# Attention scores in four row groups without stacking copies, and one PSUM bank for the convolution

## The chip, the cores and the metric

The kernel runs on one core of one Trainium2 chip. The metric is device time in microseconds (us) of one launch. Before the change three runs took 1620.99, 1621.39 and 1627.68 us; the median is 1621.39 us.

The engines are PE (TensorE matmuls; PEld is its weight load), DVE (VectorE), ACT (ScalarE), POOL (GpSimd) and SP (SyncE, which here only issues DMAs). Each works through its own list of instructions in order, and semaphores tie the lists together. PSUM, where PE writes, has eight banks of 512 fp32 values per partition, and the kernel uses all eight, before and after.

## The reference, cut to what matters

```python
# x: (1, 64, 256, 256); attention over each of the 64 rows n, 8 heads of 32
q = (msa @ Wq + bq).reshape(B, N, L, H, Hd)      # k, v alike
scores = jnp.einsum('bnihd,bnjhd->bnhij', q, k) / jnp.sqrt(jnp.float32(Hd))
pb = jnp.transpose(pair @ Wpb + bpb, (0, 3, 1, 2))
attn = jax.nn.softmax(scores + pb[:, None], axis=-1)
attn_out = jnp.einsum('bnhij,bnjhd->bnihd', attn, v).reshape(B, N, L, D)
x = layernorm(msa + attn_out @ Wo + bo) * gamma + beta
# then three times, with filters hx, hy made by a small sine network:
k = jnp.einsum('ijk,imk->ijmk', hx, hy)[0]       # separable 2-D filter per channel
y = jnp.fft.irfft2(u_f * k_f, s=(512, 512))[..., :L, :L]
x = y + x * bias[:, None, None]                  # one of the 64 rows is one channel here
```

## The kernel before, in words

The 64 rows n of x are the 64 channels of the convolutions, so one loop over n (`over_channels`) carries a 256x256 image through attention, LayerNorm and three causal convolutions. The code calls n a channel. First a prologue makes the filters and the pair bias (`pair_chunk`, bound by loading pairT), which ends near 128 us. Then every engine runs its own `step(n)` for n from 0 to 65: the first three and the last four are written out, the others are a hardware loop. Within a step the order is written by hand as a list of calls. PE's list in step n mixes the attention of channel n, the end of the attention of n-1 and the convolutions of n-2.

**Scores.** Q and K are projected (`project_T`, L227, twelve matmuls 128x128 by 256), copied by ACT (L577, L584) and split by DVE into a high and a low float32r part (`split_high` L712, `split_low` L719: QKS). A head has 32 dimensions, so one head's Q and K occupy 32 partitions. DMAs on SP's queue (`stack`, L238, sixteen per channel in the loop) copy the parts into STACK, so that one contraction over 128 partitions adds the four products high-high, low-high, high-low and low-low of a head. `scores(n, h)` (L402) is then two matmuls 128x128 by 256 per head, in eight places of the step, into two banks in turn.

**Softmax and attention.** DVE adds the bias and takes the row maxima (`maxima`, L759), ACT takes exponentials (L602), DVE inverts the sums (L768), POOL scales (`normalise`, L903), PE transposes (L426, four per head), ACT or DVE copies the transposes out (L616, L774), PE multiplies by V (`attend`, L443, outputs in four column groups of 32) and by Wo (`project_out`, L455). DVE adds the residual (L793), and `statistics`, `centre`, `normalised` (L801 to L823) are the LayerNorm.

**Convolutions.** `conv(m, layer, 0)` multiplies the image by a Toeplitz matrix along one axis (L196, L198, fp32) into C_bank[0]; ACT copies the result out twice (`copy_u`, L630, L631), DVE forms its low part (`image_low`, L750); `conv(m, layer, 1)` (L206, L211) multiplies along the other axis into C_bank[1], and DVE makes the next image (`image`, L736). In `conv(m, layer, 1)` the wait for the low part stands inside, after the first three products.

What sets the order is each engine's written list; an engine whose next call isn't ready waits, with all that stands behind it:

```python
def stack(eng, k, c):
    wait(eng, s_done, 8 * (k - 1) + (2 * c + 2))
    eng.wait_ge(qks_step, 4 * k + 4)
...
    if h % 2 == 0:
        pe.wait_ge(stack_loaded[h // 2], 64 * n + 64)
```

Of the kernel before, what the change touches and what calls it, by code (L numbers as in the profile page):

```python
# [36 lines left out]
def build(nc, x, xT, pairT, w, wpb, bpb, bcol, brow, zT, w1, w2, fbias, decay, ident, cbias, out):  # L37
# [10 lines left out]
    with ExitStack() as ctx:  # L48
# [40 lines left out]
        STACK = sb("STACK", [P, 4, 2, Q, L], f32r)  # L89
# [27 lines left out]
        PAIR_BANKS = (T_bank, (A_bank[1], C_bank[1]))  # L117
# [26 lines left out]
        stack_loaded = [sem(f"stack_loaded{c}") for c in range(4)]  # L144
# [25 lines left out]
        def over_channels(eng, step):  # L170


            for n in range(3):
                step(n)
            with eng.Fori(3, N - 2) as n:
                step(n)
            for n in range(N - 2, N + 2):
                step(n)
# [23 lines left out]
        def split_toeplitz_product(psum, layer, low_ready, signal):  # L202
# [48 lines left out]
        def _(sp):  # L251
# [54 lines left out]
            stack(sp, 0, 2)  # L306
            stack(sp, 0, 3)
# [3 lines left out]

            def step(n):
                def next_toeplitz(layer):
                    if exists(n - 2) and exists(n - 1):
                        sp.wait_ge(c_done, 6 * (n - 2) + (2 * layer + 2))
                        load_toeplitz(sp, n - 1, layer)

                def next_stack(c):
                    if exists(n) and exists(n + 1):
                        stack(sp, n + 1, c)  # L320

                def next_xt():
                    if exists(n) and exists(n + 2):
                        sp.wait_ge(xts_ready, 2 * n + 4)
                        load_xt(n + 2)

                def next_x():
                    if exists(n - 1) and exists(n):
                        sp.wait_ge(res_done, n)
                        load_x(n)  # L330

                def store():
                    if exists(n - 2):
                        sp.wait_ge(x_ready, 3 * (n - 2) + 3)
                        sp.dma_start(out[bass.ds(n - 2, 1), :, :].rearrange("a (b p) d -> p (a b) d", p=P),
                                     OUT[:, :, :]).then_inc(out_stored, 16)

                next_xt()
                next_toeplitz(0)
                next_stack(0)  # L340
                next_toeplitz(1)
                next_stack(1)
                next_x()
                store()
                next_stack(2)
                next_stack(3)
                next_toeplitz(2)

            over_channels(sp, step)
# [4 lines left out]
        def _(pe):  # L354
# [36 lines left out]
            project_T(C_bank[0], 0, q_done)  # L391
            project_T(A_bank[0], 1, k_done)
            def scores(n, h):
                if not exists(n):
                    return
                if h % 2 == 0:
                    pe.wait_ge(stack_loaded[h // 2], 64 * n + 64)
                if isinstance(n, int) and n == 0 and h == 0:
                    pe.wait_ge(filt_step, 1 + 3 * 9 + LAYERS)
                wait(pe, max_done, 16 * n + (2 * h - 2))  # L400
                for b in range(B):
                    last = nc.tensor.matmul(S_bank[h % 2][:, b * L:(b + 1) * L],  # L402
                                            STACK[:, h // 2, 0, h % 2, b * P:(b + 1) * P],
                                            STACK[:, h // 2, 1, h % 2, :], start=True, stop=True)
                last.then_inc(s_done, 1)

            def values(n):
                if not exists(n):
                    return
                pe.wait_ge(k_ready, 2 * n + 2)  # L410
                for t in range(B):
                    for i, (wp, xp) in enumerate(PARTS):
                        for k in range(B):
                            last = nc.tensor.matmul(A_bank[0][:, t * D:(t + 1) * D],
# [15 lines left out]
            def attend(n, q):  # L430
# [9 lines left out]
                for j in range(B):  # L440
                    for c in range(4):
                        h = 4 * q + c
                        last = nc.tensor.matmul(A_bank[1][32 * c:32 * c + 32, q * L:(q + 1) * L],  # L443
# [4 lines left out]
            def project_out(n):  # L448
# [3 lines left out]
                for b in range(B):  # L452
                    for i, (wp, ap) in enumerate(PARTS):
                        for k in range(Q):
                            last = nc.tensor.matmul(A_bank[1][:, b * D:(b + 1) * D],  # L455
# [4 lines left out]
            def next_q(k):  # L460
# [3 lines left out]
                wait(pe, u_low, 3 * (k - 3) + 1)  # L464
                project_T(C_bank[0], 0, q_done)

            def next_k(k):
# [3 lines left out]
                project_T(A_bank[0], 1, k_done)  # L471
# [536 lines left out]
```

## Time and profile before

| | before |
|---|---|
| median of three runs | 1621.39 us |
| profiled execution | 1615.15 us |
| its span, first to last instruction | 1613.4 us |
| mean granted TensorE clock over the span | 0.974 |

The span is what the rows below are measured in; the 1.75 us around it belong to the launch. A row of a timeline has the start in us from the span's start, the length in us, engine, line, operation, what is written and read, and a count of merged instructions; a note in brackets tells how long the engine was idle before it and what ended that. Matmuls are pipelined: a row's length includes the way of its last result, and from one row's start to the next row's start is what a block takes of PE. PE writes an fp32 matmul as two records.

### The profile page before, as it was taken

How to read it: one execution, taken by the hardware profiler on the slowest of the kernel's cores; microseconds unless marked ns; L12 is line 12 of the kernel's file. 1: busy time of each engine (PE TensorE's matmuls, PEld its weight loads, DVE VectorE, ACT ScalarE, POOL GpSimd, SP SyncE). 2: the span in 40 equal slices, each digit the busy share in tenths (PEclk: the TensorE clock that was granted, in tenths of full speed). 3: DMA queues.
4: the chain of work that ended last, by engine and by line, in shares of the span. 5: the costliest groups of instructions: out<-in, count | busy, mean ns of one | idle time of the engine just before them, and what ended most of it. 6: DMA issues, size and time to landing. Idle time of an engine off the chain costs nothing.

```text
span 1613.4 us, 46210 instructions
## 1 busy us (share of the span) xinstructions
PE 1432.4 (89%) x11952; PEld 1244.2 (77%) x11952; DVE 1182.7 (73%) x4129; ACT 1024.7 (64%) x3303; POOL 1049.4 (65%) x1733
## 2 busy tenths in 40 slices
PE   4645899999999998999999999999999999999986
PEld 1204788888888888888888888888888888888875
DVE  4204787778777887778777887778777887778774
ACT  1216667666666667666766667666766667666762
POOL 0003777677766776677777776677767777677763
PEclk8857999999999999999999999999999999999999
DMA  9797667776678777877777777877788777877773
GB/s 366 297 351 158 147 142 161 170 168 159 146 164 182 159 146 155 178 160 151 159 168 171 160 150 161 176 163 151 158 167 172 160 150 161 176 162 148 159 158 59
DMA packets 187239, 276.14 MB, mean 171 GB/s; under 512 B 24144, under 2 KB 126416, under 8 KB 185168
## 3 DMA queue, kind: packets, MB, share of 16 engines
q1 hardware_dynamic: 184672, 272.13, 74.4%
q10 hardware_dynamic: 2544, 3.74, 0.8%
q8 instruction: 11, 0.18, 0.0%
q14 instruction: 12, 0.10, 0.0%
HBM read 122.09 MB, written 19.46 MB: 88 GB/s over the span
## 4 chain that ended last, share of the span: by engine, by line
DMA 30%; SPq 27%; DVE 15%; PE 14%; issue 11%; DVEq 1%; ACT 1%; ACTq 0%; POOL 0%; POOLq 0%
DMA STACK<-QKS 25%; SPq L238 24%; DMA pair_sb<-in_pairT 5%; DVE QKS L719 5%; PE S_bank L402 3%; DVE PR L759 2%; SPq L245 2%; PE C_bank L206 2%; DVE QKS L712 2%; DVE PT L774 2%; PE T_bank L426 1%; PE C_bank L196 1%; DVE neg_max L759 1%; PE C_bank L227 1%; PE A_bank L227 1%
## 5 line engine op out<-in xcount | busy, mean ns | idle before, releaser
L903 POOL TENSOR_SCALAR PR<-PR,inv_sum 128x256 f32<-128x256 f32 x1024 | 545.1, 544 | 445.7 <-DVE inv_sum L768 443.2
L602 ACT ACTIVATE PR<-PR,neg_max 128x256 f32<-128x256 f32 x1024 | 513.3, 514 | 7.1 <-DVE neg_max L759 6.8
L759 DVE CUSTOM_DVE_ANT_0 PR<-S_bank,PB 128x256 f32<-128x256 f32 x1024 | 386.3, 417 | 115.3 <-DMA PB<-pb_dram 65.2
L616 ACT COPY PT<-T_bank 128x512 f32<-128x512 f32 x384 | 227.6, 593 | 168.9 <-PE T_bank L426 168.8
L402 PE MATMUL S_bank<-STACK 128*128 128x256 f32 x1024 | 236.6, 313 | 99.3 <-DMA STACK<-QKS 88.3
L426 PE MATMUL T_bank<-ident_sb,PR 128*128 128x128 f32 x2048 | 312.0, 275 | 5.2 <-POOL PR L903 5.2
L402 PEld LDWEIGHTS S_bank<-STACK 128*128 128x128 f32 x1024 | 156.0, 191 | 151.5 <-issue 105.2
L206 PE MATMUL C_bank<-TYS,US 128*128 128x256 f32 x1152 | 264.1, 318 | 3.7 <-ACT U L631 3.7
L426 PEld LDWEIGHTS T_bank<-ident_sb,PR 128*128 128x128 f32 x2048 | 234.4, 140 | 33.3 <-POOL PR L903 30.5
L196 PE MATMUL C_bank<-TP,X 128*128 128x256 f32 x768 | 232.9, 385 | 5.0 <-issue 4.1
L630 ACT CAST US<-C_bank 128x256 fp32r<-128x256 f32 x192 | 71.6, 373 | 255.8 <-PE C_bank L198 255.8
L602 ACT ACTIVATION_READ_ACCUMULATOR PR<-PR,neg_max 128x1 f32 x1024 | 206.0, 201 | 0.0
L736 DVE SCALAR_TENSOR_TENSOR X<-X,cbias_sb,C_bank 128x512 f32<-128x512 f32 x128 | 95.6, 747 | 116.9 <-PE C_bank L206 112.2
L206 PEld LDWEIGHTS C_bank<-TYS,US 128*128 128x128 f32 x1152 | 175.7, 190 | 5.4 <-ACT U L631 5.4
L198 PEld LDWEIGHTS C_bank<-TP,X 128*128 128x128 f32 x768 | 146.3, 191 | 20.2
L198 PE MATMUL C_bank<-TP,X 128*128 128x128 f32 x768 | 148.0, 274 | 0.0
L211 PE MATMUL C_bank<-TP,U 128*128 128x128 f32 x768 | 146.8, 272 | 0.0
L893 POOL TENSOR_TENSOR TYS<-TP,TYS 128x256 fp32r<-128x256 f32 x192 | 140.5, 732 | 0.3
L443 PE MATMUL A_bank<-PT,V 128*32 128x256 f32 x2048 | 137.1, 385 | 0.6 <-issue 0.6
L196 PEld LDWEIGHTS C_bank<-TP,X 128*128 128x128 f32 x768 | 116.4, 191 | 6.8 <-issue 5.9
L911 POOL TENSOR_TENSOR XR<-XR,brow_sb 128x256 f32<-128x256 f32 x128 | 118.8, 949 | 0.0
L211 PEld LDWEIGHTS C_bank<-TP,U 128*128 128x128 f32 x768 | 117.6, 188 | 0.0
(64 smaller groups left out, 2381.6 us busy)
## 6 DMA issues: line engine op xcount, KB each, us to landing
STACK<-QKS SPq DMA_DIRECT2D x1016, 128.0 KB, 4.1
TP<-filters_dram SPq DMA_DIRECT2D x192, 256.0 KB, 4.9
pair_sb<-in_pairT SPq DMA_DIRECT2D x16, 2048.0 KB, 10.1
XT<-in_xT SPq DMA_DIRECT2D x64, 256.0 KB, 5.1
XR<-in_x SPq DMA_DIRECT2D x64, 256.0 KB, 4.6
out<-OUT SPq DMA_DIRECT2D x64, 256.0 KB, 4.6
pb_dram<-pb_stage ACTq DMA_DIRECT2D x64, 32.0 KB
W<-in_w SPq DMA_DIRECT2D x4, 256.0 KB, 12.7
```

The lines of the kernel that those rows point to most:

```text
L196: nc.tensor.matmul(psum[:, cols], lhs[:, 0, m * P:(m + 1) * P], tile[:, ::-1], start=True, stop=False)
L198: last = nc.tensor.matmul(psum[:, m * L + P:(m + 1) * L], lhs[:, 1, m * P:(m + 1) * P], tile[:, :P - 1:-1], start=False, stop=True)
L206: return nc.tensor.matmul(psum[:, m * L:(m + 1) * L], US[:, up, m * P:(m + 1) * P], TYS[:, layer, tp, ::-1], start=start, stop=stop)
L211: nc.tensor.matmul(psum[:, m * L + P:(m + 1) * L], U[:, m * P:(m + 1) * P], TP[:, layer, 1, :P - 1:-1], start=False, stop=False)
L238: eng.dma_start(STACK[32 * g:32 * g + 32, c, :, :, :].bitcast(fp32), QKS[32 * c:32 * c + 32, parts, :, :].bitcast(fp32)).then_inc(stack_lo ...
L402: last = nc.tensor.matmul(S_bank[h % 2][:, b * L:(b + 1) * L], STACK[:, h // 2, 0, h % 2, b * P:(b + 1) * P], STACK[:, h // 2, 1, h % 2, : ...
L426: last = nc.tensor.transpose(T_bank[h % 2][:, j * L + b * P:j * L + (b + 1) * P], PR[:, h, b, j * P:(j + 1) * P], ident_sb[:, :])
L602: nc.scalar.activation(PR[:, h, b, :], PR[:, h, b, :], ACT.Exp, bias=neg_max[:, h, b:b + 1], scale=-1.0, accum_out=row_sum[:, h, b:b + 1]) ...
L616: nc.scalar.copy(PT[:, h, :, :], T_bank[h % 2][:, :]).then_inc((pt_even, pt_odd)[h % 2], 1)
L759: nc.vector.tensor_tensor_reduce(out=PR[:, h, b, :], in0=S_bank[h % 2][:, b * L:(b + 1) * L], in1=PB[:, h, b, :], scale=-1.0, scalar=3.0e3 ...
L893: nc.gpsimd.tensor_tensor(TYS[:, layer, 1, :], TP[:, layer, 1, :], TYS[:, layer, 0, :].bitcast(fp32), ALU.subtract).then_inc(tys_step[laye ...
L903: nc.gpsimd.tensor_scalar(PR[:, h, b, :], PR[:, h, b, :], inv_sum[:, h, b:b + 1], 1.0, ALU.mult, ALU.mult).then_inc(norm_done, 1)
```

## The change

Scores are computed from QKS itself. Head 4g+c has its 32 dimensions on partitions 32c to 32c+31 of column block g, so four heads of a group g use four row groups of the PE array, each with its own bank: `scores(n, g)` is 2 halves x 3 products x 4 heads = 24 matmuls of 32x128 by 256, twice a channel. The low-low product is dropped. STACK, `stack`, its DMAs and its four semaphores go; the columns of Wq and Wk are no longer permuted on the host.

The banks are dealt anew: four for scores (Q, K and V projections reuse three of these), two for transposes, one (A_bank) for attention and output projection, one (C_bank) for both sides of the convolution. So `conv(m, layer, 1)` now overwrites the bank that ACT and DVE read before, and waits for the low part ahead of its first matmul.

The lists of all five engines are written in a new order, in which the convolutions of a channel lie in the second and third step after its scores, and loop bounds, waits and prologue follow: `values(0)` and `next_q(1)` leave the prologue.

```diff
-        S_bank = [bank("S_bank0"), bank("S_bank1")]
+        S_bank = [bank(f"S_bank{c}") for c in range(4)]
...
-        A_bank = [bank("A_bank0"), bank("A_bank1")]
-        C_bank = [bank("C_bank0"), bank("C_bank1")]
...
+        A_bank = bank("A_bank")
+        C_bank = bank("C_bank")
+        Q_bank, K_bank, V_bank = S_bank[0], S_bank[1], S_bank[2]
...
-                if m == 0:
-                    nc.tensor.wait_ge(u_low, low_ready)
...
-        def stack(eng, k, c):
...
-            wait(eng, s_done, 8 * (k - 1) + (2 * c + 2))
-            eng.wait_ge(qks_step, 4 * k + 4)
-            for g, parts in enumerate((slice(0, 3, 2), slice(1, 3, 1), slice(0, 4, 3), slice(1, 4, 2))):
-                eng.dma_start(STACK[32 * g:32 * g + 32, c, :, :, :].bitcast(fp32),
-                              QKS[32 * c:32 * c + 32, parts, :, :].bitcast(fp32)).then_inc(stack_loaded[c], 16)
...
+                pe.wait_ge(qks_step, 4 * n + 4)
...
+                wait(pe, max_done, 16 * n + 8 * g)
...
+                for b in range(B):
+                    for i, (qp, kp) in enumerate(PARTS):
+                        for c in range(4):
+                            rows = slice(32 * c, 32 * c + 32)
+                            last = nc.tensor.matmul(S_bank[c][:, b * L:(b + 1) * L],
+                                                    QKS[rows, qp, g, b * P:(b + 1) * P], QKS[rows, 2 + kp, g, :],
+                                                    start=(i == 0), stop=(i == len(PARTS) - 1))
...
+                pe.wait_ge(max_done, 16 * n + 6)
...
-                wait(pe, u_low, 3 * (k - 3) + 1)
-                project_T(C_bank[0], 0, q_done)
+                wait(pe, max_done, 16 * (k - 1) + 10)
+                project_T(Q_bank, 0, q_done)
...
+                    pe.wait_ge(u_low, 3 * m + (layer + 1))
...
-                    split_toeplitz_product(C_bank[1], layer, 3 * m + (layer + 1), c_done)
...
+                    split_toeplitz_product(C_bank, layer, c_done)
...
+                project_out(n - 2)
+                if begins(n, 1):
+                    next_q(n)
+                conv(n - 3, 1, 1)
+                transposes(n - 1, 2)
+                transposes(n - 1, 3)
+                if begins(n, 1):
+                    next_k(n)
+                conv(n - 3, 2, 0)
+                transposes(n - 1, 4)
+                attend(n - 1, 0)
+                transposes(n - 1, 5)
+                conv(n - 3, 2, 1)
                 scores(n, 0)
...
                 transposes(n - 1, 6)
...
                 transposes(n - 1, 7)
                 conv(n - 2, 0, 0)
...
                 attend(n - 1, 1)
...
```

PE's list goes on with `values(n)`, `transposes(n, 0)`, `conv(n - 2, 0, 1)`, `transposes(n, 1)`, `scores(n, 1)`, `conv(n - 2, 1, 0)`, and then begins again. In the rows below S_bank, T_bank, A_bank, C_bank are the PSUM banks, PR the probabilities, PT their transposes, TP and TYS the Toeplitz tiles.

The first place is PE around the last layer's second side. Before, two matmuls of scores (L402) stand between most blocks:

```order
L196 MATMUL C_bank<-TP,X 128x256
L198 MATMUL C_bank<-TP,X 128x128
L196 MATMUL C_bank<-TP,X 128x256
L198 MATMUL C_bank<-TP,X 128x128
L227 MATMUL A_bank<-XTS,WS 128x256 x12
L402 MATMUL S_bank<-STACK 128x256 x2
L426 MATMUL T_bank<-ident_sb,PR 128x128 x4
L206 MATMUL C_bank<-TYS,US 128x256 x2
L211 MATMUL C_bank<-TP,U 128x128
L206 MATMUL C_bank<-TYS,US 128x256 x3
L211 MATMUL C_bank<-TP,U 128x128
L206 MATMUL C_bank<-TYS,US 128x256
```

After the change PE has, from the transposes of head 4 to those of heads 6 and 7:

```order
L419 MATMUL T_bank<-ident_sb,PR 128x128 x4
L436 MATMUL A_bank<-PT,V 32x256 x8
L419 MATMUL T_bank<-ident_sb,PR 128x128 x4
L209 MATMUL C_bank<-TYS,US 128x256 x2
L214 MATMUL C_bank<-TP,U 128x128
L209 MATMUL C_bank<-TYS,US 128x256 x3
L214 MATMUL C_bank<-TP,U 128x128
L209 MATMUL C_bank<-TYS,US 128x256
L394 MATMUL S_bank<-QKS 128x256 x24
L419 MATMUL T_bank<-ident_sb,PR 128x128 x8
```

The scores of four heads are now one block (L394), behind the last convolution of channel n-3, and whatever that convolution waits for holds them too.

The second place is DVE between `image(m, 1)` and `image_low(m, 2)`, which PE's last layer needs. Before:

```order
L736 SCALAR_TENSOR_TENSOR X<-X,cbias_sb,C_bank 128x512
L768 RECIPROCAL inv_sum<-row_sum 128x2
L712 CAST QKS<-QK 128x512
L719 TENSOR_TENSOR QKS<-QK,QKS 128x512
L793 TENSOR_TENSOR Y<-A_bank,XR 128x512
L768 RECIPROCAL inv_sum<-row_sum 128x2 x2
L801 BN_STATS stats<-Y 128x6 x2
L759 ISA PR,neg_max<-S_bank,PB 128x256
L759 ISA neg_max 128x1
L759 ISA PR,neg_max<-S_bank,PB 128x256
L759 ISA neg_max 128x1
L750 TENSOR_TENSOR US<-C_bank,US 128x256
```

After:

```order
L714 SCALAR_TENSOR_TENSOR X<-X,cbias_sb,C_bank 128x512
L771 TENSOR_TENSOR Y<-A_bank,XR 128x512
L746 RECIPROCAL inv_sum<-row_sum 128x2
L779 BN_STATS stats<-Y 128x6 x2
L690 CAST QKS<-QK 128x512
L697 TENSOR_TENSOR QKS<-QK,QKS 128x512
L746 RECIPROCAL inv_sum<-row_sum 128x2
L787 BN_AGGR mean_var<-stats 128x2 x2
L789 TENSOR_SCALAR var_eps<-mean_var 128x2
L791 SCALAR_TENSOR_TENSOR Y<-Y,mean_var,brow_sb 128x256 x2
L690 CAST QKS<-QK 128x512
L728 TENSOR_TENSOR US<-C_bank,US 128x256
```

Between the two the maxima of a head went out, and the whole of `centre` and the second cast of the splits came in.

## Rows read from the trace of the kernel before

**Rows 1.** Page: busy time of each engine, share of the span, instructions.

```profile
PE 1432.4 (89%) x11952; PEld 1244.2 (77%) x11952; DVE 1182.7 (73%) x4129; ACT 1024.7 (64%) x3303; POOL 1049.4 (65%) x1733
```

**Rows 2.** Waits: who waited for what, total us, times, longest.

```profile
PE S_bank L402 <- DMA STACK<-QKS: 88.3, 67, 2.5
```

**Rows 3.** One line (L793, the residual, once a channel): durations, first and last start.

```profile
L793 DVE TENSOR_TENSOR Y<-A_bank,XR x64: 677/692/693, 165.3 to 1590.1; 128x512 f32<-128x512 f32 x64
```

**Rows 4.** Windows, one channel: length, busy us of PE, PEld, DVE, ACT, POOL, clock.

```profile
800.60:823.20 22.60, 21.30 (x185) 19.13 (x183) 18.01 (x65) 15.50 (x52) 16.53 (x28) 1.00 0.77 162
```

**Rows 5.** Timeline of PE, the same channel.

```profile
800.62 1.66 PE L455 MATMUL A_bank<-WS,AO 128*128 128x256 f32 x12
802.12 0.59 PE L196 MATMUL C_bank<-TP,X 128*128 128x256 f32 x2
...
803.42 0.60 PE L426 MATMUL T_bank<-ident_sb,PR 128*128 128x128 f32 x4
803.95 1.07 PE L443 MATMUL A_bank<-PT,V 128*32 128x256 f32 x16
804.95 0.66 PE L426 MATMUL T_bank<-ident_sb,PR 128*128 128x128 f32 x4
805.37 0.48 PE L206 MATMUL C_bank<-TYS,US 128*128 128x256 f32 x2
...
806.79 0.50 PE L402 MATMUL S_bank<-STACK 128*128 128x256 f32 x2
807.13 1.58 PE L414 MATMUL A_bank<-WS,XTS 128*128 128x256 f32 x12
...
812.40 0.49 PE L402 MATMUL S_bank<-STACK 128*128 128x256 f32 x2 [1.27 <-DMA STACK<-QKS]
...
814.17 1.58 PE L227 MATMUL C_bank<-XTS,WS 128*128 128x256 f32 x12
815.59 0.40 PE L206 MATMUL C_bank<-TYS,US 128*128 128x256 f32 x2
...
816.74 0.40 PE L402 MATMUL S_bank<-STACK 128*128 128x256 f32 x2
...
822.63 0.40 PE L402 MATMUL S_bank<-STACK 128*128 128x256 f32 x2
822.87 0.60 PE L426 MATMUL T_bank<-ident_sb,PR 128*128 128x128 f32 x4
823.23 1.66 PE L455 MATMUL A_bank<-WS,AO 128*128 128x256 f32 x12
```

**Rows 6.** Timeline of PE, prologue: the filter network, two row groups of 64.

```profile
49.60 1.51 PE L365 MATMUL S_bank<-hid,w_sb 64*64 64x256 f32 x12
```

**Rows 7.** Timeline of DVE, the channel of rows 5.

```profile
800.35 0.75 DVE L736 SCALAR_TENSOR_TENSOR X<-X,cbias_sb,C_bank 128x512 f32<-128x512 f32 x1
...
801.09 0.40 DVE L712 CAST QKS<-QK 128x512 fp32r<-128x512 f32 x1
801.53 0.77 DVE L719 TENSOR_TENSOR QKS<-QK,QKS 128x512 fp32r<-128x512 f32 x1
802.31 0.69 DVE L793 TENSOR_TENSOR Y<-A_bank,XR 128x512 f32<-128x512 f32 x1
802.92 0.22 DVE L768 RECIPROCAL inv_sum<-row_sum 128x2 f32<-128x2 f32 x2
803.06 0.73 DVE L801 BATCH_NORM_STATS2 stats<-Y 128x6 f32<-128x256 f32 x2
...
804.38 0.42 DVE L750 TENSOR_TENSOR US<-C_bank,US 128x256 fp32r<-128x256 f32 x1
804.72 0.24 DVE L809 BATCH_NORM_AGGREGATE mean_var<-stats 128x2 f32<-128x6 f32 x2
...
805.35 1.41 DVE L813 SCALAR_TENSOR_TENSOR Y<-Y,mean_var,brow_sb 128x256 f32<-128x256 f32 x2
...
817.05 0.75 DVE L736 SCALAR_TENSOR_TENSOR X<-X,cbias_sb,C_bank 128x512 f32<-128x512 f32 x1 [1.75 <-PE C_bank L206]
```

More of the change, by code:

```diff
@@ L168, in exists, with begins, over_channels @@
             return not isinstance(channel, int) or 0 <= channel < N
-        def over_channels(eng, step):
-            for n in range(3):
+        def begins(channel, first):
+            return exists(channel) and not (isinstance(channel, int) and channel < first)
+        def over_channels(eng, step, ahead, behind):
+            for n in range(-ahead, behind + 1):
                 step(n)
-            with eng.Fori(3, N - 2) as n:
+            with eng.Fori(behind + 1, N - ahead) as n:
                 step(n)
-            for n in range(N - 2, N + 2):
+            for n in range(N - ahead, N + behind):
                 step(n)
@@ L200, in toeplitz_product, with split_toeplitz_product @@
             last.then_inc(signal, 1)
-        def split_toeplitz_product(psum, layer, low_ready, signal):
+        def split_toeplitz_product(psum, layer, signal):
             def wide(m, up, tp, start=False, stop=False):
@@ L310, in _ @@
                 load_toeplitz(sp, 0, layer)
-            def step(n):
[L313 to L347, printed above, removed]
@@ L349, in _, with next_xt, next_toeplitz, next_x @@
-            over_channels(sp, step)
+            def next_xt(n):
+                sp.wait_ge(xts_ready, 2 * n)
+                load_xt(n)
+            def next_toeplitz(m, layer):
+                sp.wait_ge(c_done, 6 * (m - 1) + (2 * layer + 2))
+                load_toeplitz(sp, m, layer)
+            def next_x(n):
+                sp.wait_ge(res_done, n)
+                load_x(n)
+            def store(m):
+                if not exists(m):
+                    return
+                sp.wait_ge(x_ready, 3 * m + 3)
+                sp.dma_start(out[bass.ds(m, 1), :, :].rearrange("a (b p) d -> p (a b) d", p=P),
+                             OUT[:, :, :]).then_inc(out_stored, 16)
@@ L709, in split_high @@
                 if which == 0:
-                    for c in range(4):
-                        wait(dve, stack_loaded[c], 64 * n)
+                    wait(dve, s_done, 2 * n)
                 nc.vector.tensor_copy(QKS[:, 2 * which, :, :].rearrange(flat_ql),
@@ L856, in step @@
-                image_low(n - 2, 2)
-                centre(n - 1)
-                inverse(n, 7)
-                image(n - 2, 2)
-                normalised(n - 1)
-            over_channels(dve, step)
+                maxima(n - 3, 7)
+                inverse(n - 3, 4)
+                image(n - 5, 1)
+                residual(n - 4)
+                inverse(n - 3, 5)
+                statistics(n - 4)
+                if begins(n - 2, 1):
+                    split_high(n - 2, 0, q_ready)
+                if begins(n - 2, 1):
+                    split_low(n - 2, 0)
@@ new lines, in step @@
+                inverse(n - 3, 6)
+                centre(n - 4)
+                if begins(n - 2, 1):
+                    split_high(n - 2, 1, k_ready)
+                image_low(n - 5, 2)
+                if begins(n - 2, 1):
+                    split_low(n - 2, 1)
+                inverse(n - 3, 7)
+                normalised(n - 4)
+                image(n - 5, 2)
+                attention_low(n - 3, 0)
+                maxima(n - 2, 0)
+                copy_pt(n - 3, 7)
+                maxima(n - 2, 1)
@@ new lines, in step @@
+                maxima(n - 2, 2)
+                inverse(n - 2, 0)
+                image_low(n - 4, 0)
+                inverse(n - 2, 1)
+                maxima(n - 2, 3)
+                inverse(n - 2, 2)
+                image(n - 4, 0)
+                attention_low(n - 3, 1)
+                copy_pt(n - 2, 1)
+                inverse(n - 2, 3)
+                maxima(n - 2, 4)
+                maxima(n - 2, 5)
+                image_low(n - 4, 1)
+                maxima(n - 2, 6)
+            over_channels(dve, step, -2, 5)
```

242 lines of the change are left out of this document (98 added, 144 removed).

## The prediction

> **What bounds the kernel now.** I read the page first. PE is busy 89% of the span, the four others 64 to 77% [rows 1]. Then the period of the loop: the residual of LayerNorm starts once a channel, first at 165.3 and last at 1590.1 us, so 63 intervals take 1424.8 us, 22.62 us each [rows 3]. The loop is thus nearly all of the time, and what one period loses counts 63 times. A window of one period says how it is filled: PE 21.30 of 22.60 us, DVE 18.01, POOL 16.53, ACT 15.50, and the granted clock is 1.00, the 2.4 GHz level [rows 4]. PE has one wait worth a name: 1.27 us for a STACK copy, in front of the third pair of scores [rows 5]; over the run such waits sum to 88.3 us, 1.38 us a channel [rows 2]. So the loop is PE's list of matmuls plus one wait for a DMA. In PE's timeline the reader is to see the price of a block, taken from its start to the start of the next: a projection of twelve matmuls 1.42 (1.50 for the output projection), the fp32 side of a convolution 1.30, the other side 1.15, four transposes 0.36, attend 1.00 [rows 5].
>
> **What the change removes.** (1) The STACK copies. PE's wait goes: 1.27 us of the period shown. SP's other loads lose sixteen neighbours a channel; they were early enough before, I count nothing for them. (2) The eight pairs of scores, 0.34 us the first in rows 5 (806.79 to 807.13), 0.24 the last (822.63 to 822.87), 0.24 to 0.43 the eight, 2.47 us together.
>
> **What it adds.** 48 matmuls of 32x128 by 256, in twelve rounds of four heads. No row shows four row groups of one column group writing four banks, so the price needs bounds. The nearest row is the filter network: its matmuls sit in two row groups of 64 (and two column groups). A 256-column fp32 record takes 0.217 us in line (the 1.30 us of a convolution's first side are six such widths). Twelve in line would be 2.6 us; the row has 1.51, six pairs and a tail [rows 6]. Attend says the same of column groups: sixteen records, 3.5 us in line, take 1.00, four at a time [rows 5]. So I take a round of four as one matmul of a projection, 1.42/12 = 0.118 us. A change of tile shape costs something at both ends: transposes in front of attend take 0.53 instead of 0.36, those behind it 0.42, and attend has 0.13 over its four rounds of 0.217, so about 0.3 us a block. Two blocks a channel are 2 x (6 x 0.118 + 0.3) = 2.0 us. The lower end is without the switch, 1.4; the upper end is all 48 in line, 48 x 0.118 + 0.6 = 6.3 us. I take 2.0, since both rows with groups run them together.
>
> The Trainium skill ("TensorE: Matmul & The Clock Gate", Part 3, Measured speedup vs the span model) gives 3.07x rather than 4x for four row groups of K=32 at 512 columns. No run here shows it; by that figure, as an estimate, a round is 1.3 matmuls, the scores cost 0.4 us a channel more, and the forecast below would move up by some 27 us.
>
> **PE's list in the new order, without waits.** By the difference: 22.61 - 1.27 - 2.47 + 2.0 = 20.9 us. By adding the blocks of rows 5 in the new order: 20.4. I take 20.6.
>
> **What is late next.** C_bank now serves both sides of a convolution. Between the layers that is no new wait, since each side needs the other's result anyway, but within a layer PE now has to see the low part before it starts the second side, where it had three products to do first. I followed PE's new list from one convolution block to the next and asked each time what ACT and DVE have to do in between. One place comes out late: conv(m, 2, 1), which needs image_low(m, 2). DVE starts from image(m, 1), which waits for conv(m, 1, 1): 0.31 us from the end of that block to DVE's start (816.74 to 817.05) [rows 5, 7]. Then DVE's new list, all from rows 7, each to the next start where rows follow one another: image with a reciprocal 0.74, residual 0.61, reciprocal 0.07, statistics 0.73, cast 0.44, its subtraction 0.78, reciprocal (within the overlaps), centre 0.63 + 1.41, second cast 0.40, image_low 0.42, and 0.1 for the signal to PE (no row; a third of the 0.31). Rows that don't wait overlap by 0.08 at two of these places. Sum: 0.31 + 0.74 + 0.61 + 0.07 + 0.73 + 0.44 + 0.78 + 2.04 + 0.40 + 0.42 + 0.1 - 0.16 = 6.5 us.
>
> PE has in that time: two transposes 0.72, the K projection 1.42, conv(m, 2, 0) 1.30, transposes 0.53, attend 1.00, transposes 0.42: 5.4 us [rows 5]. So PE comes 1.1 us early and stands in front of conv(m, 2, 1), with the scores of four heads, two transposes and the next convolution behind it. In the order before, DVE did a head's maxima there instead of centre, and image_low began 4.03 us after image (800.35 to 804.38) [rows 7]. ACT's copy isn't late there: conv(m, 2, 0) ends 3.4 us after conv(m, 1, 1) by the blocks above, and two copies later DVE is still short of centre's end.
>
> All other places I find with 0.3 us or more to spare, closest the image in front of conv(m, 1, 0). So the loop is one ring: DVE 6.5 us and the rest of PE's list, 20.6 - 5.4 = 15.2. **New period 21.7 us**, 0.9 less than 22.62; 63 x 0.9 = 57 us.
>
> **The ends.** The prologue loses two projections that lay beside pair loads: nothing. The ramp loses waits for STACK, the last channel lies a step deeper but its steps are emptier. I take -10 us, with bounds -25 (the waits of the first steps and a shorter tail) and +15 (most of a period).
>
> **Sum.** 1615.15 - 57 - 10 = 1548 us for an execution like the profiled one. The median of three runs lay 6 us above the profiled execution, so **1554 us**, 4% faster.
>
> **Rivals.**
> - *PE alone is the bound.* DVE's chain is shorter than I add it up, or the wait is absorbed elsewhere. For it: DVE would have 18.0 of 20.6 us to do [rows 4]. Against it: the 6.5 us are plain rows, and no other work can pass in DVE's list. Period 20.6, 63 x 2.0 = 126 us and the ends: 1479, with the 6 us 1485.
> - *DVE is late further down.* After image_low DVE has the split, normalised, an image and three heads' maxima before PE's values can begin, and reaches them about when PE does. Half a microsecond lost there makes 22.2: 1615 - 25 - 10 + 6 = 1586. For it: 18 us busy of 21.7 in strict order. Against: 3.7 us of idle a period remain, and part of it stands ahead of the chain, so lateness doesn't add up from channel to channel.
> - *The other side: row groups that write the same partitions go one after another.* Four row groups put four values per partition out at once, into four banks; the rows show this for no pair, since both row groups of the filter network write their own partitions. In line the scores cost 6.3 instead of 2.0, the period is 26.0, and the time 1615 + 63 x 3.4 - 10 + 6 = 1825. It turns the result around from scores of about 3.1 us a channel, rounds of 0.21 us.
> - *Weights are not loaded ahead.* In rows 5 the twelve matmuls of a projection come 0.118 us apart with weights of 128 columns each, so their loads run beside matmuls. If a load into a row group has to wait for the matmul in that group, each round doubles, 1.4 us a channel more: period 23.1, and 1615 + 63 x 0.5 - 10 + 6 = 1643. The Trainium skill has this as a rule ("TensorE: Matmul & The Clock Gate", Part 3, The mechanism): weight loads overlap running matmuls only where the row group differs. By that rule the projections, which use all rows, couldn't keep 0.118; the trace disagrees for whole-array matmuls, and no row tells of tiled ones.
>
> **How the numbers follow.** Forecast 0.48, DVE late further down 0.19, PE alone 0.15, in line 0.09, weights not ahead 0.09. The range for 8 in 10 goes from 1485 (half of the PE-alone case outside) to 1645 (all of the in-line case and half of the last outside). The likeliest case alone, with the ends' bounds, goes from 1535 to 1580. About 0.5%, 8 us, is what a measurement can tell from no change. Faster by more: the forecast, PE alone and most of the second case, 0.79. Within: edges of the second case and of the last, 0.07. Slower: in line and half of the last, 0.14.
>
> **What would show it.** In the new profile: S_bank matmuls of four banks starting together, and a block of 24 in about 1.0 us (right) or 2.9 (in line); no DMA in PE's waits; PE idle about 1.1 us in front of C_bank's second side, once a channel, put down to DVE's US; the residual's starts 21.7 us apart. I am wrong if a block of scores takes over 1.5 us, or if PE stands somewhere else in the step, as before values or the first transposes, or not at all.

## The result and the profile after

The changed kernel takes 1529.49 us (median of 4 runs, 1526.27 to 1533.05). The kernel before, run beside it on the same chip, takes 1624.54 us. The ratio is 0.9408 with a 95% interval of 0.9361 to 0.9455: about 6% faster, where I had forecast 1554 us, 4%. The profiled execution took 1528.25 us with a span of 1526.5. The page of the changed kernel, busy time and the chain that ended last:

```profile
PE 1425.5 (93%) x14000; PEld 1215.8 (80%) x14000; DVE 1137.0 (74%) x4129; ACT 1021.9 (67%) x3303; POOL 992.8 (65%) x1733
...
PE 90%; DMA 6%; issue 2%; DVE 1%; ACT 1%; SPq 0%; POOL 0%; ACTq 0%; DVEq 0%; POOLq 0%
```

The same chain row of the kernel before:

```profile
DMA 30%; SPq 27%; DVE 15%; PE 14%; issue 11%; DVEq 1%; ACT 1%; ACTq 0%; POOL 0%; POOLq 0%
```

There the chain ran more through the copies and the queue that issues them than through PE; now nearly all of it is PE.

PE did not get shorter work. It is busy 1425.5 us where it was busy 1432.4 [rows 1], and the span fell by 87 us: what went is idle time. The residual, once a channel, tells where (same columns as rows 3):

```profile
L771 DVE TENSOR_TENSOR Y<-A_bank,XR x64: 669/684/686, 149.6 to 1503.1; 128x512 f32<-128x512 f32 x64
```

The 63 intervals take 1353.5 us, 21.48 each, where they took 22.62 [rows 3]. (In the steady loop an interval is 21.60; the last two are 1.5 and 5.6 shorter. Below, periods are always this mean over 63.) So the balance of the two spans is: the loop 1424.8 - 1353.5 = 71.3 us; the part before the first residual 165.3 - 149.6 = 15.7 us; the part after the last one nothing (23.3 and 23.4). Together 87.0.

The waits of PE (engine, line, what was waited for, total us, times, longest), against the row of [rows 2]:

```profile
PE C_bank L209 <- issue: 19.3, 62, 0.3
PE S_bank L407 <- DVE neg_max L737: 8.4, 3, 7.7
...
PE C_bank L209 <- ACT U L610: 5.3, 4, 1.5
```

```profile
PEld C_bank L209 <- issue: 31.7, 61, 0.5
```

STACK is gone from the list, and no DMA of the loop has taken its place. One new row is there once a channel: C_bank's matmul with the low part, L209, in PE's list and, longer, in that of its weight loads. PE's timeline over one channel shows the place, and the new score blocks, against rows 5:

```profile
801.46 0.66 PE L419 MATMUL T_bank<-ident_sb,PR 128*128 128x128 f32 x4
802.43 0.47 PE L209 MATMUL C_bank<-TYS,US 128*128 128x256 f32 x2 [0.31 <-issue]
...
803.75 0.98 PE L394 MATMUL S_bank<-QKS 32*128 32x256 f32 x24
804.66 1.09 PE L419 MATMUL T_bank<-ident_sb,PR 128*128 128x128 f32 x8
805.59 0.60 PE L199 MATMUL C_bank<-TP,X 128*128 128x256 f32 x2
...
809.47 0.60 PE L419 MATMUL T_bank<-ident_sb,PR 128*128 128x128 f32 x4
809.83 0.49 PE L209 MATMUL C_bank<-TYS,US 128*128 128x256 f32 x2
...
811.07 0.60 PE L419 MATMUL T_bank<-ident_sb,PR 128*128 128x128 f32 x4
811.60 0.98 PE L394 MATMUL S_bank<-QKS 32*128 32x256 f32 x24
812.51 0.70 PE L199 MATMUL C_bank<-TP,X 128*128 128x256 f32 x2
...
816.77 0.40 PE L209 MATMUL C_bank<-TYS,US 128*128 128x256 f32 x2
...
817.93 1.03 PE L419 MATMUL T_bank<-ident_sb,PR 128*128 128x128 f32 x8
818.72 1.66 PE L228 MATMUL S_bank<-XTS,WS 128*128 128x256 f32 x12
820.22 0.59 PE L199 MATMUL C_bank<-TP,X 128*128 128x256 f32 x2
...
823.06 0.66 PE L419 MATMUL T_bank<-ident_sb,PR 128*128 128x128 f32 x4
824.03 0.47 PE L209 MATMUL C_bank<-TYS,US 128*128 128x256 f32 x2 [0.32 <-issue]
```

Twenty-four matmuls of 32 rows take 0.91 us from the block's start to the next block (803.75 to 804.66, 811.60 to 812.51). The single records behind these rows show the four heads' matmuls of a round starting within 6 to 11 ns, and the next four 116 to 120 ns later (223 ns after the first round). And in front of conv(m, 2, 1) four transposes that took 0.42 us before take 0.97 (801.46 to 802.43, 823.06 to 824.03): the loop stands still there for 0.55 us. PE's rows show only 0.31 of it; the weight loads' row has 31.7 / 61 = 0.52.

The rows put this idle time down to "issue", that is, to nothing that the profile shows. By the times PE waits for DVE there, and the experiments below test it. DVE's timeline from the end of conv(m, 1, 1), which PE's rows above put at 817.93, to conv(m, 2, 1) at 824.03, against rows 7:

```profile
818.25 0.75 DVE L714 SCALAR_TENSOR_TENSOR X<-X,cbias_sb,C_bank 128x512 f32<-128x512 f32 x1 [1.57 <-PE C_bank L209]
818.92 0.68 DVE L771 TENSOR_TENSOR Y<-A_bank,XR 128x512 f32<-128x512 f32 x1
819.52 0.16 DVE L746 RECIPROCAL inv_sum<-row_sum 128x2 f32<-128x2 f32 x1
819.63 0.76 DVE L779 BATCH_NORM_STATS2 stats<-Y 128x6 f32<-128x256 f32 x2
820.30 0.41 DVE L690 CAST QKS<-QK 128x512 fp32r<-128x512 f32 x1
820.75 0.85 DVE L697 TENSOR_TENSOR QKS<-QK,QKS 128x512 fp32r<-128x512 f32 x1
821.52 0.15 DVE L746 RECIPROCAL inv_sum<-row_sum 128x2 f32<-128x2 f32 x1
821.60 0.22 DVE L787 BATCH_NORM_AGGREGATE mean_var<-stats 128x2 f32<-128x6 f32 x2
821.85 0.17 DVE L789 TENSOR_SCALAR var_eps<-mean_var 128x2 f32<-128x2 f32 x1
821.93 1.33 DVE L791 SCALAR_TENSOR_TENSOR Y<-Y,mean_var,brow_sb 128x256 f32<-128x256 f32 x2
823.18 0.41 DVE L690 CAST QKS<-QK 128x512 fp32r<-128x512 f32 x1
823.51 0.41 DVE L728 TENSOR_TENSOR US<-C_bank,US 128x256 fp32r<-128x256 f32 x1
```

The image waits for PE (1.57 us idle before it), then DVE has no gap above 0.04 us until image_low ends at 823.92, and PE goes on 0.11 us later. The whole chain is 6.10 us; PE's own list in that stretch is 5.55. That is the ring that the prediction named. The page's chain row, with 1% for DVE, doesn't show it, since the wait that closes it is put down to "issue".

### The profile page after: what moved, and what is told of

Read it like the earlier page. It is cut to its first block, busy times and chain, and to the rows that moved or that the text cites. A ratio compares the mean times of both kernels' runs of the same rounds, so it can differ in the third digit from the quotient of the medians.

```text
span 1526.5 us, 48718 instructions
## 1 busy us (share of the span) xinstructions
PE 1425.5 (93%) x14000; PEld 1215.8 (80%) x14000; DVE 1137.0 (74%) x4129; ACT 1021.9 (67%) x3303; POOL 992.8 (65%) x1733
## 4 chain that ended last, share of the span: by engine, by line
PE 90%; DMA 6%; issue 2%; DVE 1%; ACT 1%; SPq 0%; POOL 0%; ACTq 0%; DVEq 0%; POOLq 0%
PE T_bank L419 16%; PE C_bank L199 12%; PE S_bank L228 11%; PE C_bank L209 10%; PE A_bank L436 8%; PE S_bank L394 7%; PE S_bank L407 7%; PE A_bank L448 6%; PE C_bank L214 6%; PE C_bank L201 6%; DMA pair_sb<-in_pairT 5%; PE A_bank L362 1%; PE C_bank L362 1%; DVE PR L737 1%; DMA PB<-pb_dram 0%
## 5 line engine op out<-in xcount | busy, mean ns | idle before, releaser
L888 POOL TENSOR_SCALAR PR<-PR,inv_sum 128x256 f32<-128x256 f32 x1024 | 527.1, 527 | 474.0 <-DVE inv_sum L746 474.0
L737 DVE CUSTOM_DVE_ANT_0 PR<-S_bank,PB 128x256 f32<-128x256 f32 x1024 | 374.0, 417 | 55.0 <-DMA PB<-pb_dram 54.1
L595 ACT COPY PT<-T_bank 128x512 f32<-128x512 f32 x384 | 214.2, 592 | 139.1 <-PE T_bank L419 139.1
L419 PE MATMUL T_bank<-ident_sb,PR 128*128 128x128 f32 x2048 | 294.2, 276 | 0.5 <-ACT PT L595 0.4
L209 PE MATMUL C_bank<-TYS,US 128*128 128x256 f32 x1152 | 263.4, 318 | 24.5 <-issue 19.3
L419 PEld LDWEIGHTS T_bank<-ident_sb,PR 128*128 128x128 f32 x2048 | 227.5, 141 | 36.0 <-POOL PR L888 27.2
L228 PE MATMUL S_bank<-XTS,WS 128*128 128x256 f32 x1536 | 207.4, 284 | 1.1 <-DVE neg_max L737 1.1
L209 PEld LDWEIGHTS C_bank<-TYS,US 128*128 128x128 f32 x1152 | 175.3, 190 | 38.3 <-issue 31.7
L581 ACT ACTIVATION_READ_ACCUMULATOR PR<-PR,neg_max 128x1 f32 x1024 | 201.6, 197 | 0.0
L228 PEld LDWEIGHTS S_bank<-XTS,WS 128*128 128x128 f32 x1536 | 189.9, 188 | 3.0 <-issue 1.7
L394 PE MATMUL S_bank<-QKS 32*128 32x256 f32 x3072 | 126.4, 295 | 2.5 <-ACT pb_stage L533 1.4
L728 DVE TENSOR_TENSOR US<-C_bank,US 128x256 fp32r<-128x256 f32 x192 | 80.9, 421 | 62.2 <-ACT U L610 62.2
```

Of the source, the lines that this page charges most:

```text
L209: return nc.tensor.matmul(psum[:, m * L:(m + 1) * L], US[:, up, m * P:(m + 1) * P], TYS[:, layer, tp, ::-1], start=start, stop=stop)
L228: last = nc.tensor.matmul(psum[:, m * L:(m + 1) * L], WS[:, which, wp, k, m * P:(m + 1) * P], XTS[:, xp, k, :], start=(i + k == 0), stop=( ...
L394: last = nc.tensor.matmul(S_bank[c][:, b * L:(b + 1) * L], QKS[rows, qp, g, b * P:(b + 1) * P], QKS[rows, 2 + kp, g, :], start=(i == 0), s ...
L419: last = nc.tensor.transpose(T_bank[h % 2][:, j * L + b * P:j * L + (b + 1) * P], PR[:, h, b, j * P:(j + 1) * P], ident_sb[:, :])
L581: nc.scalar.activation(PR[:, h, b, :], PR[:, h, b, :], ACT.Exp, bias=neg_max[:, h, b:b + 1], scale=-1.0, accum_out=row_sum[:, h, b:b + 1]) ...
L595: nc.scalar.copy(PT[:, h, :, :], T_bank[h % 2][:, :]).then_inc((pt_even, pt_odd)[h % 2], 1)
```

## The experiments

Theory: the period is a ring through DVE, closed at conv(m, 2, 1), and 0.55 us of it is the wait there; the gain is the copies' wait; the scores are cheap because four row groups run together. Each part has a rival below. The two early moves, the scores in line and the copies put back ran on one chip, where the kernel before took 1617.29 us; the two pads, the kernel without later copies and the prologue's edit ran on another, where it took 1620.32. Ratios are to the kernel before on the same chip.

**Is the wait before conv(m, 2, 1) worth its whole length?** In the first version, the residual and the statistics go ahead of image(m, 1) in DVE's step, so that the chain behind the image is shorter:

```diff
-                image(n - 5, 1)
                 residual(n - 4)
-                inverse(n - 3, 5)
                 statistics(n - 4)
+                image(n - 5, 1)
+                inverse(n - 3, 5)
```

> Theory (ring through DVE): residual and statistics (1.3 us of DVE) move into DVE's idle time ahead of image(m, 1), so image_low(m, 2) is ready before PE reaches conv(m, 2, 1). PE's 0.55 us in front of that block go, the period falls from 21.60 to about 21.05 us, 62 x 0.55 = 34 us, about 1495 us. Rival (PE waits elsewhere instead): the wait appears at another block, period 21.4 to 21.6, 1515 to 1530 us. Rival (residual is itself late there and holds the image): period above 21.6.

Measured: 1496.84 us, ratio to the kernel before 0.926 (0.9213 to 0.9308). The residual's row, and PE at the place of the wait:

```profile
L771 DVE TENSOR_TENSOR Y<-A_bank,XR x64: 669/671/692, 148.7 to 1466.1; 128x512 f32<-128x512 f32 x64
```

```profile
804.89 0.66 PE L419 MATMUL T_bank<-ident_sb,PR 128*128 128x128 f32 x4
805.30 0.48 PE L209 MATMUL C_bank<-TYS,US 128*128 128x256 f32 x2
```

The transposes are back at 0.41 us and the period is (1466.1 - 148.7) / 63 = 20.91, which is 0.57 less than 21.48. **This version is faster than both kernels**: its ratio is 0.926, that of the changed kernel 0.9408.

In the second version DVE's list keeps its order but for image_low(m, 2), which goes between the two halves of centre:

```diff
     nc.vector.scalar_tensor_tensor(Y[:, b, :], Y[:, b, :], mean_var[:, b, 0:1], ...
+    if b == 0:
+        between()
...
-                centre(n - 4)
+                centre(n - 4, lambda: image_low(n - 5, 2))
...
-                image_low(n - 5, 2)
```

> image_low(m, 2) moves between the two halves of centre, some 1.2 us earlier on DVE; DVE's sum of work up to the maxima that values waits for stays the same. Theory (the ring runs on through DVE to the maxima of head 2): PE gains at conv(m, 2, 1) but loses part in front of values; DVE gains only its own 0.30 us wait for conv(m, 2, 1): period about 21.25 to 21.3, some 20 us, 1509 us. Rival (the ring closes at conv(m, 2, 1)): the whole 0.55 us, period 21.05, 1495 us.

Measured: 1498.88 us, ratio 0.9263 (0.9218 to 0.9308).

```profile
L771 DVE TENSOR_TENSOR Y<-A_bank,XR x64: 670/684/687, 151.1 to 1471.6; 128x512 f32<-128x512 f32 x64
```

Period 20.96. I expected only a part of the wait back, since DVE's later work (maxima, splits) would be as late as before; that was wrong. Moving image_low about a microsecond forward gave 0.52 of the 0.55 us. So the ring closes at conv(m, 2, 1) and nowhere behind it: with either edit PE's rows show no wait that comes once a channel, and PE's list alone is the period.

**Is that chain what sets the period, and not DVE's load?** The same extra instruction, a 128x512 addition of DVE, stands once inside the chain and once in the idle time before image(m, 0):

```diff
+            def pad(n):
+                if exists(n):
+                    nc.vector.tensor_tensor(pad_out[...], W[:, 0, :, :]..., W[:, 1, :, :]..., ALU.add)
...
                 image(n - 5, 1)
+                pad(n - 5)
```

> One more DVE instruction a channel (an add of two constant 128x512 tiles, about 0.75 us, into a tile nobody reads), right behind image(m, 1), inside the chain that ends with image_low(m, 2). Theory (the period is the ring through this chain): all of it reaches the end, period 21.60 + 0.7 = 22.3 us, 62 x 0.7 = 43 us, about 1572 us. Rival (the 0.55 us in front of conv(m, 2, 1) is spare time of PE that something else would fill): under half of it, below 1550 us.

Measured: 1568.98 us, ratio 0.9678 (0.9633 to 0.9722).

```profile
L778 DVE TENSOR_TENSOR Y<-A_bank,XR x64: 671/683/686, 148.4 to 1539.9; 128x512 f32<-128x512 f32 x64
```

```profile
817.65 0.66 PE L420 MATMUL T_bank<-ident_sb,PR 128*128 128x128 f32 x4
819.22 0.47 PE L210 MATMUL C_bank<-TYS,US 128*128 128x256 f32 x2 [0.91 <-issue]
```

The instruction takes 0.60 us from its start to the next (813.51 to 814.11 in DVE's timeline), the period becomes 22.09, 0.61 more, and PE's idle time at the place grows from 0.31 to 0.91. In the other place:

```diff
+                pad(n - 4)
                 image(n - 4, 0)
```

> The same DVE instruction in front of image(m, 0), where DVE waits 1.33 us for PE. Theory: nothing, period 21.6, 1529 us. Rival (DVE's sum of work counts wherever it stands): as the other pad, 1572 us.

Measured: 1529.36 us, ratio 0.9433 (0.939 to 0.9477).

```profile
L778 DVE TENSOR_TENSOR Y<-A_bank,XR x64: 671/684/685, 150.1 to 1503.2; 128x512 f32<-128x512 f32 x64
```

Period 21.48, as without it, although DVE is busy 55 us more (1192.4 against 1137.0). DVE's load doesn't matter; its order between one matmul and another does.

**Do the row groups have to run together?** Here the score block has the head as its outermost loop, so that six matmuls in a row use one row group:

```diff
-                for b in range(B):
-                    for i, (qp, kp) in enumerate(PARTS):
-                        for c in range(4):
+                for c in range(4):
+                    for b in range(B):
+                        for i, (qp, kp) in enumerate(PARTS):
```

> The same 24 matmuls a block with the head outermost, so that neighbours in PE's list share a row group and only the change of head could overlap. Theory (what makes a block 0.91 us is four row groups at once): 24 in line at 0.118 is 2.8 us, a block 1.95 us longer, period 21.6 + 3.9 = 25.5, about 1770 us. Rival (PE overlaps row groups whatever the list's order, or a round's price is not concurrency): 1530 us.

Measured: 1662.33 us, ratio 1.028 (1.0219 to 1.0341). PE's timeline:

```profile
807.50 2.02 PE L394 MATMUL S_bank<-QKS 32*128 32x256 f32 x24
809.45 0.70 PE L199 MATMUL C_bank<-TP,X 128*128 128x256 f32 x2
```

```profile
L771 DVE TENSOR_TENSOR Y<-A_bank,XR x64: 671/685/687, 152.2 to 1635.6; 128x512 f32<-128x512 f32 x64
```

The same 24 matmuls take 1.95 us instead of 0.91, twice a channel 2.08 us, and the period rises by 2.06 to 23.55: slower than the kernel before. So the running together decides the sign of the change, as the in-line rival had it. It was cheaper than the 2.8 us a block that I expected. The single records show that much still runs together: in a typical block nine of the 23 starts follow the one before by under 10 ns, three of them at a change of head by the list's order, and six elsewhere. The records don't name the row group, so which matmuls overlap there stays open. A block wholly in line was not had.

**What were the copies worth, and by what?** First their traffic: sixteen transfers of 128 KB a channel are put back on SP's queue, from a tile that doesn't change into one that nobody reads:

```diff
+            def copies(m, c):
...
+                wait(sp, stack_loaded[c], 64 * m)
+                for g in range(4):
+                    sp.dma_start(STACK[32 * g:32 * g + 32, c, :, :, :], W[32 * c:32 * c + 32, 0:2, :, :])
...
+                copies(n - 4, 0)
                 if begins(n - 3, 1):
                     next_toeplitz(n - 3, 0)
+                copies(n - 4, 1)
...
```

> Sixteen DMAs of 128 KB a channel put back on SP's queue, from a constant tile into a tile nobody reads; nothing waits for them but the next ones. Theory (the copies cost by PE's wait alone, their traffic nothing): within 5 us of 1529. Rival (the traffic slowed DVE, ACT and POOL: their busy time fell by 46, 3 and 57 us with the change): DVE's part of the ring, 6 of 21.6 us, grows by 4%, period about 21.85, 1545 us.

Measured: 1531.84 us, ratio 0.9481 (0.9435 to 0.9528). The page, what was moved by DMA, and the residual's row:

```profile
DMA packets 162660, 276.11 MB, mean 180 GB/s; under 512 B 24144, under 2 KB 126416, under 8 KB 160592
```

```profile
L787 DVE TENSOR_TENSOR Y<-A_bank,XR x64: 671/684/687, 150.5 to 1503.8; 128x512 f32<-128x512 f32 x64
```

Bytes as before the change (276.14 MB), though in fewer packets (162660 against 187239); period as after it (21.48), and DVE, ACT and POOL busy as after it within 1 us. The traffic cost nothing.

Then the wait: the kernel before with the copies of channel 0 only. The scores of all later channels use channel 0's copy, so this kernel leaves out part of the computation; its list of matmuls is that of before. DVE waited for the copies too, ahead of the cast that overwrites QKS (L712), and this wait goes with them, as in the change.

```diff
-                    if exists(n) and exists(n + 1):
-                        stack(sp, n + 1, c)
+                    return
...
-                    pe.wait_ge(stack_loaded[h // 2], 64 * n + 64)
+                    pe.wait_ge(stack_loaded[h // 2], 64)
...
-                        wait(dve, stack_loaded[c], 64 * n)
+                        if not (isinstance(n, int) and n == 0):
+                            dve.wait_ge(stack_loaded[c], 64)
```

> The kernel before with the STACK copies of channel 0 alone: every later channel's scores use channel 0's STACK, so its result is not the reference's; order, banks and the eight pairs of scores stay. Theory (the copies cost PE's wait and nothing takes its place): period 22.75 - 1.5 = 21.3 us, 80 us, about 1540 us. Rival (in the old order the next wait is close behind, for the splits' and maxima's engine DVE): period over 22, 1580 us or more.

Measured: 1493.22 us, ratio 0.922 (0.9184 to 0.9256).

```profile
L793 DVE TENSOR_TENSOR Y<-A_bank,XR x64: 676/678/693, 159.0 to 1463.3; 128x512 f32<-128x512 f32 x64
```

Period (1463.3 - 159.0) / 63 = 20.70. Without its copies the old loop loses 1.92 us a channel, more than the change gained (1.14), and more than I expected (its period was to be 21.3). The old list of matmuls without waits, 20.70, is also shorter than the new one without its wait, 20.91 in the first experiment.

**The time before the loop.** The kernel before kept two projections, values(0) and next_q(1), in its prologue; here they stand in the first step, as in the changed kernel:

```diff
-            values(0)
-            next_q(1)
...
-                if not early:
-                    values(n)
+                values(n)
...
```

> The kernel before with values(0) and next_q(1) in step 0 instead of in front of the second half of the pair loop. Theory (PE's two waits there, 68.3 to 74.1 us, hold the pair loads, and this is where the first scores' 12 us come from): the first scores start 8 to 12 us earlier, near 118 us, 1610 us or a little above, as step 0 now has the two projections. Rival (the eight STACK copies on ACT's queue in the prologue hold the stores of the pair bias): the first scores stay near 128 us, 1620 us.

Measured: 1612.65 us, ratio 0.9964 (0.9939 to 0.999). The first score matmuls, and the residual:

```profile
L402 PE MATMUL S_bank<-STACK x1024: 274/283/583, 119.8 to 1564.3; 128*128 128x256 f32 x171
```

```profile
L788 DVE TENSOR_TENSOR Y<-A_bank,XR x64: 675/692/693, 159.2 to 1582.7; 128x512 f32<-128x512 f32 x64
```

The first scores come at 119.8 us where they came at 127.8 before and at 115.8 in the changed kernel; the first residual at 159.2, where it was 165.3 and 149.6. So by the first residual this edit is about 6 of the 15.7 us that the changed kernel gained ahead of the loop; by the first scores it is 8.0, the least I expected. These are single executions: the kernel without later copies, which runs the same prologue as the kernel before, has its first scores at 124.0, so such starts differ by some 4 us without a cause in the program. The medians are 7.7 us apart.

## Why the prediction came out right, and where its terms were off

**The mechanism held.** Of the four things that it asked of the profile three are there: four heads' matmuls start together, a block in 0.91 us; no DMA is left in PE's waits in the loop; and the residual's starts are 21.60 us apart in the steady loop against 21.7. The fourth is there in part: PE stands once a channel in front of C_bank's second side, but for 0.55 us instead of 1.1, and the profile puts it down to "issue"; that DVE's US is the last to come is shown by the times and the experiments. The forecast was 24 us too high: 14 us in the loop (57 us forecast, 71.3 measured), 6 ahead of it (10 and 15.7), and 5 for the 6 us by which I set the median above the profiled execution, which here lie 1 apart. Of the 14 us in the loop 6 are the ring (0.1 us, 63 times); most of the others are the last two intervals, 7 us short in all, where I took 63 times the steady period.

**The ring, 21.7 against 21.60.** DVE's chain was summed to 6.5 us and is 6.10. One term makes nearly all of it: centre, taken as 0.63 + 1.41 = 2.04 [rows 7], takes 1.58 (821.60 to 823.18). Part of the 0.63 was a tiny instruction, the addition of epsilon, which is slow only in the old kernel (before, then after; min, median and maximum in ns):

```profile
L811 DVE TENSOR_SCALAR var_eps<-mean_var x64: 170/448/797, 167.6 to 1592.7; 128x2 f32<-128x2 f32 x64
```

```profile
L789 DVE TENSOR_SCALAR var_eps<-mean_var x64: 169/169/169, 152.6 to 1505.0; 128x2 f32<-128x2 f32 x64
```

It was not the copies' traffic that slowed it: with the traffic put back the median is still 169. The old kernel's trace shows an instruction of POOL under way when it starts:

```profile
804.68 0.73 POOL L893 TENSOR_TENSOR TYS<-TP,TYS 128x256 fp32r<-128x256 f32 x1
804.99 0.44 DVE L811 TENSOR_SCALAR var_eps<-mean_var 128x2 f32<-128x2 f32 x1
```

In 62 of the 64 channels the two overlap, and in three quarters of these the addition ends 21 to 26 ns after POOL's instruction. The kernel without later copies has the same lists, but there POOL's instruction mostly ends 65 ns after the addition starts, and the addition's median is 186. Why the one holds the other no run here shows. PE in the chain's time was 5.4 by the prediction and is 5.55; the wait was to be 1.1 and is 0.55; the rest of PE's list was 15.2 and is 15.5. The errors of 0.4 and 0.3 nearly cancel, which is luck.

**What the scores and the copies were worth: two wrong terms that cancel by luck.** I gave the copies 1.27 us, the wait that the trace names [rows 5], and the scores a saving of 2.47 - 2.0 = 0.47. The runs say 1.92 for the copies and a loss of 0.21 for the new list, scores and order together: -1.74 forecast, -1.71 measured. The copies' term was too small because I read PE's waits alone. The chain row of the kernel before, with more for SP's queue and DMA than for PE, was a sign that more hung on the copies, and the waits of PE's weight loads show it. These are, for the scores (busy time, mean ns of one, then idle time before them and what ended it), first in the old kernel, then in the one without the later copies:

```profile
L402 PEld LDWEIGHTS S_bank<-STACK 128*128 128x128 f32 x1024 | 156.0, 191 | 151.5 <-issue 105.2 <-DVE neg_max L759 32.8 <-DMA STACK<-QKS 10.0
```

```profile
L401 PEld LDWEIGHTS S_bank<-STACK 128*128 128x128 f32 x1024 | 156.6, 191 | 37.7 <-issue 33.5 <-ACT pb_stage L551 2.3 <-DVE neg_max L759 1.0
```

The difference is 113.8 us, 1.81 a channel, close to the 1.92 of the runs. Of it 0.50 is a second wait: the scores stood for DVE's maxima (32.8 us), in a place where PE's own rows show 8.3 us in 4 times, and it goes when the copies go. By the starts of PE's rows, averaged from 400 to 1300 us, the two places cost 1.60 and 0.27 us a channel. DVE itself stood for the copies in the old kernel:

```profile
L712 DVE CAST QKS<-QK 128x512 fp32r<-128x512 f32 x128 | 54.8, 428 | 44.1 <-DMA STACK<-QKS 32.1 <-ACT QK L577 11.9
```

That would make its maxima late; it was not tested by itself.

The scores' term was the wrong way round although the block itself is cheaper than I said, 2 x 0.91 = 1.82 us. The price stands beside it. Compare, block by block, a channel of the first experiment (799.76 to 820.78 us) with one of the kernel without later copies (800.01 to 820.85), where PE's rows have no wait in either. The scores take 1.83 us against 2.33. But the transposes take 3.53 against 3.24, the convolutions' first sides 4.04 against 3.79, their second sides 3.73 against 3.64 and the projections 5.88 against 5.83: 0.50 us won, 0.68 lost.

Part of the loss lies at the changes of tile shape, in the changed kernel's rows: a second side that follows transposes takes 1.32 ahead of the scores and 1.24 ahead of transposes (802.43 to 803.75, 809.83 to 811.07); four transposes take 0.53 ahead of the scores and 0.36 elsewhere (811.07 to 811.60, 809.47 to 809.83). Eight transposes take 0.93 behind the scores against 0.79 (804.66 to 805.59, 817.93 to 818.72), but these stand in front of a first side, where four transposes took 0.08 more in the old kernel too. That makes some 0.3 us a channel at the scores' edges. The Trainium skill ("TensorEngine Tiling (Array Packing)", Tiling Modes, Key Properties) says that a change of tiling mode drains TensorE; the longer blocks at these edges agree with it, though no run tests it by itself. How the rest divides between tile shape and the new order, no run separates. I had put 0.3 a block for the edges; of it 0.2 is inside the block (0.91 against six rounds of 0.118), and what the neighbours lose is more than the remaining 0.1.

So the period's account, from the runs: 22.62 - 1.92 (copies) + 0.21 (a longer list: tile edges and order) + 0.57 (the wait that the order of DVE's list adds) = 21.48. The whole gain is the wait for the copies, and over a third of it is given back.

**The ends.** I took -10 us and called the prologue's edit nothing, because the two projections lay beside loads. It is about 6 us. In the old prologue PE waited 2.18 us for ACT and 2.22 us for POOL in front of these projections, and the chunk of pair projections behind them started at 74.06 us where it starts at 64.73 in the changed kernel. The matmuls were hidden; the waits that they brought in front of other work were not. The other 9 us of the 15.7 were not tested one by one. The kernel without the later copies also has its first residual 6 us earlier (159.0), but 3.8 of these are there at its first scores, before any copy is left out, so at most 2.5 us point to the copies and the rest stays open. The tail was to be shorter and is the same.

**The rivals.** *PE alone* (20.6): refuted for the change, but it is what the first experiment reaches, at 20.91. *DVE late further down*: refuted by the second experiment, which left everything behind image_low where it was. *In line*: refuted, and the scores with the head outermost, only partly in line, already turn the result. *Weights not loaded ahead*: refuted. By one sentence of the Trainium skill ("TensorE: Matmul & The Clock Gate", Part 3, The mechanism) a weight load overlaps matmuls only of another row group; the trace disagrees. In the records each row group's next load starts while its own matmul runs, and rounds of four come every 117 ns, no later than a projection's matmuls (0.118 by rows 5). The 3.07x of the Trainium skill ("TensorE: Matmul & The Clock Gate", Part 3, Measured speedup vs the span model) for four row groups at 512 columns isn't what a round of these blocks of 256 columns shows: the rounds run at the full four. A whole block, 24 x 0.118 = 2.83 us of matmuls in 0.91, comes to 3.1, near it; what is lost is lost once a block, at the first round (223 ns from its start to the next round's) and at the end.

## What to carry to other kernels

A removed wait is priced by the loop's period without it, not by the row that names it; leave the waited-for work out in one run, and that run gives the price. Here four small tiles that ran side by side cost what one full matmul costs, so count rounds, and what the neighbours lose at the changes of tile shape, not matmuls. When a buffer is shared, follow the in-order list of each producer from the last release to the next use: here one engine's 6.1 us between two matmuls decided, and moving one instruction by a microsecond gave 0.52 us a channel back, while adding one in an idle place cost nothing.

## What the runs showed of the hardware

- Matmuls in four row groups of 32, all writing partitions 0 to 127 of four different banks, start within 6 to 11 ns; a round of four takes 116 to 120 ns at 256 columns, as one whole-array matmul of a projection does (1.42 us for twelve). Only the first round of a block takes 223.
- With six matmuls of one row group in a row in the list, 24 take 1.95 us: nine of the 23 starts still follow the one before by under 10 ns, not only at a change of group.
- Four transposes took 0.53 us ahead of blocks of another tile shape (the 32-row scores, attend) and 0.36 ahead of a convolution's whole-array second side.
- Sixteen extra transfers of 128 KB every 21.6 us (93 to 180 GB/s) slowed no engine measurably: 21.48 us a channel with and without, and busy times within 1 us.
- A 128x2 addition on DVE took 448 ns in the median where it started during a TENSOR_TENSOR of POOL, and mostly ended 21 to 26 ns after that did; it took 169 where none was under way.
